# New step orders on four engines of a delta-rule attention kernel: GpSimd's round cut elsewhere, taps, projections and level work interleaved differently

## The chip, the cores and the metric

The kernel runs on the 8 NeuronCores of one Trainium2 chip. Every core computes 128 of the 1024 output rows (2 sequences of 512 tokens); nothing is exchanged between cores. The metric is the device time of the slowest core in microseconds (us).

## The reference, cut to what matters

A layer norm, then a gated delta-rule attention over 16 heads and a Hadamard-rotated feed-forward block, both added to the input:

```python
q = _short_conv(hidden @ q_w, q_conv_w)        # 4 taps, then silu; k and v likewise
gk = -exp(A_log) * softplus(hidden @ f_w1 @ f_w2 + dt_bias)
beta = sigmoid(hidden @ b_w)
def step(S, inp):                              # one token, per head
    S = S * exp(g_t)[..., None]
    err = v_t - einsum('bhk,bhkv->bhv', k_t, S)
    S = S + b_t[..., None, None] * (k_t[..., None] * err[..., None, :])
    return S, einsum('bhk,bhkv->bhv', q_t, S)
o = o * rsqrt(mean(o * o) + EPS) * o_norm_w * sigmoid(hidden @ g_w1 @ g_w2 + g_b2)
x = x + o.reshape(B, T, H * Dv) @ o_w + ffn(xn)
```

## The kernel before, in words

Heads are worked in 8 groups (0 to 7) of 2. For each group the token recurrence is turned into blocks of 128 tokens: a triangular system is inverted in 7 levels (runs of 1, 2, 4, ... 64 tokens), then a scan over 4 chunks carries the state. All of it is fp32.

Each engine's program is a list of *steps*, written out by hand: `first_steps` (the start), `body` (one round, run 7 times by `iterations`) and `last_steps` (the end). In round i the body works on four groups at once: b = i+1 (projections and taps begin), m = i (scores and levels begin), s = i-1 (levels end, scan of chunks 0 and 1), f = i-2 (end of the scan, output). Engines meet through semaphores alone, and each engine goes through its list strictly in order, so a step that waits holds up all steps behind it on that engine. No scheduler changes the order. The steps that matter here, with their lines:

- GpSimd (POOL): `first_scales` (L349 to L353) begins a group's decay scaling; `scale(g, l)` (L369 keys with queries, L373 keys, L378 totals) goes from level l-1 to l, and for l > 1 waits for `scores(g, l-1)` of TensorE, which waits for the first two instructions of the scale before. `scale(g, 1)` waits for VectorE's `pair_products(g)` instead. `root` (L333), `output_root` (L337), `spread_queries` (L384) and `spread_blocks` (L394; waits for `update_r(g, 4)`) stand between them.
- TensorE (PE): `project_*` (L486), `scores(g, l)` (L516, L524, L527), `x_product` (L559) and `r_product` (L574) of a level, `sums_of_products` (L670), `turn_half`, `x_half`, `r_half` (L593 to L611), `pair_scores` (L495), `spread_c` (L544), and the scan: `scan_u` (L638), `scan_out` (L652; L657 and L659 for the last chunk), `scan_state` (L620).
- ScalarE (ACT): everything that leaves PSUM through an activation: `k_out`, `q_out`, `v_out` (L975, L977, L990), `x_out` (L1096), `u_out` (L1062), `keys_out`, `silu`, squares, softplus, exponentials.
- VectorE (DVE): the taps (`conv_q`, `conv_k`, `conv_v`, all L1312), `products` (L1454), `turn_sums`, `level_masks` (L1369, L1371), `update_r` (L1425), `turn_r` (L1405), `scaled_v` (L1491), `norm_sums`, `normalize` (L1508, L1510), `begin_r` (L1396), `pair_products` (L1349), `diagonal` (L1338), `next_state` (L1446), `right_side` (L1430), `gated`, `add_out`.

`x_product(s, 3)` needs `turn_r(s, 3)`, which needs `update_r(s, 2)`, which needs `r_product(s, 2)`. `normalize(f)` needs `output_root(f)`. `scan_u(f, 3)` needs `right_side(f, 3)`, which needs `scan_state(f, 3)`. In the last steps the feed-forward blocks (`ffn_gate_up`, L767) fill the gaps of the last group's scan.

Of the kernel before, what the change touches and what calls it, by code (L numbers as in the profile page):

```python
# [95 lines left out]
def program(nc, io, sb, ps, names):  # L96
# [173 lines left out]
    with nc.Block() as block:  # L270
# [47 lines left out]
        def _(pool):  # L318
# [81 lines left out]
            def first_steps():  # L400

                first_scales(0)
                scale(0, 1)
                scale(0, 2)
                scale(0, 3)
                scale(0, 4)
                scale(0, 5)
                root(0)
                scale(0, 6)
                spread_queries(0)  # L410
                spread_blocks(0)
                scale(0, 7)
                first_scales(1)
                scale(1, 1)
                scale(1, 2)
                scale(1, 3)
                scale(1, 4)

            def body(b, m, s, f):
                if m is not None:  # L420
                    scale(m, 5)
                    root(m)
                    spread_queries(m)
                    scale(m, 6)
                    spread_blocks(m)
                    scale(m, 7)
                if b is not None:
                    first_scales(b)
                if s is not None:
                    output_root(s)  # L430
                if b is not None:
                    scale(b, 1)
                    scale(b, 2)
                    scale(b, 3)
                    scale(b, 4)

            def last_steps():

                output_root(LAST)
# [6 lines left out]
        def _(pe):  # L446
# [339 lines left out]
            def first_steps():  # L786

                low_rank(1)
                project_k(0, 0)
                project_k(0, 1)  # L790
                project_q(0)
                low_rank(0)
                beta_logits()
                project_g(0, 0)
                project_g(0, 1)
                sums_of_products(0)
                project_g(1, 0)
                project_g(1, 1)
                pair_scores(0)
                scores(0, 1)  # L800
                project_k(1, 0)
                project_k(1, 1)
                spread_c(0)
                scores(0, 2)
                project_v(0, 0)
                project_q(1)
                x_product(0, 1)

            def body(b, m, s, f):
# [10 lines left out]
                if f is not None:  # L820
                    scan_state(f, 3)
                    scan_u(f, 3)
                if s is not None:
                    r_product(s, 2)
                    project_gate(s)
                    scores(s, 4)
                    x_product(s, 3)
                if f is not None:
                    scan_out(f, NCH - 1)
                if m is not None:  # L830
                    sums_of_products(m)
                if s is not None:
                    r_product(s, 3)
                    scores(s, 5)
                    turn_v(s, 0)
                    turn_v(s, 1)
                    x_product(s, 4)
# [19 lines left out]
                if m is not None:  # L857
                    pair_scores(m)
                if s is not None:
                    scan_out(s, 0)  # L860
                if m is not None:
                    spread_c(m)
                if s is not None:
                    scan_state(s, 1)
                if m is not None:
                    scores(m, 1)
                if b is not None:
                    project_k(b, 1)
                if m is not None:
                    project_v(m, 0)  # L870
                if s is not None:
                    scan_u(s, 1)
                if m is not None:
                    scores(m, 2)
# [10 lines left out]
            def last_steps():  # L885

                r_product(7, 1)
                scores(7, 3)
                project_v(7, 1)
                scan_u(6, 2)  # L890
                scores(7, 4)
                scan_out(6, 2)
                x_product(7, 2)
                scan_state(6, 3)
                scan_u(6, 3)
                project_gate(7)
                scores(7, 5)
                r_product(7, 2)
                x_product(7, 3)
                r_product(7, 3)  # L900
                x_product(7, 4)
                turn_v(LAST, 0)
                r_product(LAST, 4)
                scores(LAST, 6)
                turn_v(LAST, 1)
                x_product(LAST, 5)
                scan_out(6, NCH - 1)
                r_product(LAST, 5)
                turn_keys(LAST)
                turn_half(LAST)  # L910
                x_half(LAST)
                r_half(LAST)
                ffn_rotate()
                scan_u(LAST, 0)
                scan_out(LAST, 0)
                ffn_gate_up(0, 1)
                scan_state(LAST, 1)
                ffn_gate_up(2, 3)
                scan_u(LAST, 1)
                ffn_gate_up(4, 5)  # L920
# [4 lines left out]
                turn_o(LAST - 1)  # L925
                scan_out(LAST, 2)
                scan_state(LAST, 3)
                scan_u(LAST, 3)
                out_product(LAST - 1)
# [11 lines left out]
        def _(act):  # L941
# [212 lines left out]
            def first_steps():  # L1154

                decay_scales()
                k_out(0, 0)
                q_out(0)
                low_rank_out(1)
                k_out(0, 1)  # L1160
                low_rank_out(0)
                decay_softplus(0, 0)
                decay_softplus(0, 1)
                decay_out(0)
                beta_out()
                silu("k", k_s[0 % 2], 0)
                silu("q", q_s, 0)
                key_square(0)
# [3 lines left out]
                k_out(1, 0)  # L1172
                v_out(0, 0)
                k_out(1, 1)
                q_out(1)
                x_out(0, 1)
                silu("q", q_s, 1)
                silu("k", k_s[1 % 2], 1)

            def body(b, m, s, f):  # L1180
                if s is not None:
                    v_out(s, 1)
                    x_out(s, 2)
                if m is not None:
                    query_square(m)
                    key_square(m)
                if f is not None:
                    u_out(f, 3)
                if s is not None:
# [638 lines left out]
```

How the kernel before makes its waits and increments, by code:

```python
def wait(eng, sem, value):  # L85
    if value > 0:
        eng.wait_ge(sem, value)
# [182 lines left out]
        @block.sync  # L271
# [9 lines left out]
            def loads(b, m, s, f):  # L281
# [15 lines left out]
                    wait(sp, sem["out_ready"], s - 1)  # L297
                    sp.dma_start(wc[s % 2][:, :], io["o_w"][s * P:(s + 1) * P, :])\
                      .then_inc(sem[f"c_rows_loaded{s % 2}"], 16)
                if s == 1:
                    sp.dma_start(sb["d"][:, KT * INTER:2 * KT * INTER], io["w_gate"]).then_inc(sem["gate_loaded"], 16)
                    sp.dma_start(sb["d"][:, 0:KT * INTER], io["w_up"]).then_inc(sem["up_loaded"], 16)
                if s == GROUPS - 1:
                    sp.wait_ge(sem["r_prod"], product(s, SMALL))
                    sp.dma_start(w_down, io["w_down"]).then_inc(sem["down_loaded"], 16)
            iterations(loads, range(-1, GROUPS + 2))
            sp.wait_ge(sem["acc_added"], GROUPS)
            sp.wait_ge(sem["ffn_added"], 1)
            sp.dma_start(io["out"], acc[:, :]).then_inc(sem["stored"], 16)
            sp.wait_ge(sem["stored"], 16)
# [1 line left out]
        @block.gpsimd  # L317
# [5 lines left out]
            pool.memset(zeroed, 0.0).then_inc(sem["zeroed"], 1)
            pool.wait_ge(sem["filled"], 3)
            pool.wait_ge(sem["var"], 1)
# [2 lines left out]
            def root(g):  # L329
                pool.wait_ge(sem["ss_step"], g + 1)
                wait(pool, sem["vn_ready"], PAIR * (g - 1))
                wait(pool, sem["rq_ready"], 2 * (g - 1))
```

## Time and profile before

| | us |
|---|---|
| median of 3 runs | 420.49 (419.66 to 426.0) |
| the profiled execution | 419.23 |
| its slowest core, core 5, first to last instruction (the span) | 417.4 |
| its other cores | 410.0 to 416.4 |
| around the span | 1.8 |

On core 5 PE is busy 357.4 us (86% of the span), POOL 254.6, DVE 247.5 and ACT 204.6. PE has 8504 matmul records, most of them tiny (32x32 weights with 16 columns). The profile gives PE's granted clock as a share of full speed: 1.00 is the 2.4 GHz level, and a stretch at half of it is the 1.2 GHz level. A row of the timeline merges equal instructions that follow each other; what stands in square brackets is the idle time before it and what ended that.

### The profile page before, as it was taken

The numbers are of one execution on the slowest core, as the hardware profiler recorded it, in microseconds if no ns is written. First come the engines' busy times: TensorE is split into PE (matmuls) and PEld (weight loads), VectorE is DVE, ScalarE is ACT, GpSimd is POOL, SyncE is SP. The second block draws the span as 40 slices with busy tenths as digits, with TensorE's granted clock in tenths as the row PEclk, the third lists the DMA queues.
The fourth block names the chain that finished last, engine by engine and source line by source line (L and its number), as shares of the span: only waits on it lengthen the run. The fifth ranks groups of instructions, "written<-read, shape, count | busy, mean of one in ns | idle before, by whom it ended". The sixth has DMA issues, their size and how long they took to land. (4 is left out here: it accounts for less than half of the span.)

```text
span 417.4 us, 19436 instructions; the slowest of 8 cores (410.0 to 417.4 us)
## 1 busy us (share of the span) xinstructions
PE 357.4 (86%) x8504; PEld 260.6 (62%) x8504; DVE 247.5 (59%) x630; ACT 204.6 (49%) x398; POOL 254.6 (61%) x233
## 2 busy tenths in 40 slices
PE   1737779998889888989999998988998979879986
PEld 1422446766666656567657766676656767668874
DVE  3066487358945884685477646784167746374273
ACT  2293555456654665465545645555446532242421
POOL 3008538894889487955885578656685588774000
PEclk9997965999999999995999699978699586985999
DMA  7202020000090004000300030002000020000200
GB/s 212 90 0 104 3 67 5 2 4 4 5 312 22 4 5 131 2 5 4 131 2 4 5 127 6 3 5 68 2 2 4 5 68 2 28 5 4 101 2 13
DMA packets 5412, 16.32 MB, mean 39 GB/s; under 512 B 848, under 2 KB 1744, under 8 KB 4944
## 3 DMA queue, kind: packets, MB, share of 16 engines
q1 hardware_dynamic: 4464, 14.48, 10.5%
q8 instruction: 67, 1.10, 1.0%
q10 hardware_dynamic: 864, 0.60, 0.6%
q14 instruction: 17, 0.14, 0.1%
HBM read 14.94 MB, written 0.13 MB: 36 GB/s over the span
## 5 line engine op out<-in xcount | busy, mean ns | idle before, releaser
L369 POOL TENSOR_TENSOR kq<-kq,level_matrices 128x640 f32<-128x640 f32 x48 | 67.9, 1414 | 65.8 <-PE ps L516 63.3
L373 POOL TENSOR_TENSOR k<-k,level_matrices 128x512 f32<-128x512 f32 x48 | 59.1, 1230 | 0.0
L486 PE MATMUL ps<-xnT,wa 128*128 128x131 f32 (+1 forms) x128 | 42.7, 472 | 1.5 <-ACTq L979 1.5
L1312 DVE SCALAR_TENSOR_TENSOR v<-level_matrices,wb,v 128x511 f32<-128x511 f32 (+2 forms) x48 | 41.5, 917 | 1.2 <-ACT level_matrices L977 1.2
L1312 DVE SCALAR_TENSOR_TENSOR k<-level_matrices,wa,k 128x511 f32<-128x511 f32 (+2 forms) x48 | 36.7, 801 | 7.3 <-ACT level_matrices L977 5.9
L574 PEld LDWEIGHTS ps<-r_q,level_matrices 32*32 32x32 f32 x2048 | 24.6, 122 | 20.5 <-issue 12.4
L516 PEld LDWEIGHTS ps<-kq,k 128*32 128x32 f32 x2048 | 22.4, 117 | 17.5 <-issue 8.7
L349 POOL TENSOR_TENSOR kq<-k,a 128x1024 f32<-128x1024 f32 x8 | 19.0, 2370 | 23.3 <-ACT q L1012 23.3
L486 PE MATMUL ps<-xnT,wb 128*128 128x512 f32 x64 | 32.9, 639 | 0.0
L559 PE MATMUL ps<-t_q,level_matrices 32*32 32x16 f32 x2048 | 25.9, 187 | 8.0 <-DVE t_q L1405 7.9
L574 PE MATMUL ps<-r_q,level_matrices 32*32 32x16 f32 x2048 | 28.3, 192 | 4.8 <-ACT level_matrices L1096 2.6
L516 PE MATMUL ps<-kq,k 128*32 128x16 f32 (+1 forms) x2048 | 26.1, 194 | 7.0 <-POOL k L373 5.7
L559 PEld LDWEIGHTS ps<-t_q,level_matrices 32*32 32x32 f32 x2048 | 22.8, 115 | 11.7 <-issue 10.8
L1062 ACT ACTIVATE u<-ps 128x256 f32<-128x256 f32 x32 | 12.2, 382 | 33.1 <-PE ps L638 32.0
L486 PEld LDWEIGHTS ps<-xnT,wa 128*128 128x128 f32 x128 | 20.0, 200 | 13.3 <-issue 12.8
L975 ACT ACTIVATE k<-ps,wa 128x512 f32<-128x512 f32 x16 | 11.0, 687 | 32.2 <-PE ps L486 30.5
L394 POOL TENSOR_TENSOR r_t<-r_q,cst 128x1024 f32<-128x1024 f32 x8 | 15.1, 1892 | 16.1 <-DVE r_q L1425 16.1
L1096 ACT ACTIVATE level_matrices<-ps 128x128 f32<-128x128 f32 x32 | 8.9, 280 | 29.7 <-PE ps L559 27.1
L337 POOL TENSOR_TENSOR tiny<-tiny,powers 128x2 f32<-128x2 f32 x8 | 5.5, 693 | 29.0 <-DVE tiny L1504 29.0
L1498 DVE TENSOR_REDUCE tiny<-oT 128x2 f32<-128x256 f32 x8 | 3.3, 418 | 32.5 <-ACT oT L1072 32.5
L369 POOL TENSOR_TENSOR kq<-kq,a 128x640 f32<-128x640 f32 x8 | 15.4, 1929 | 11.2 <-DVE pairs L1349 11.2
L638 PEld LDWEIGHTS ps<-rhs,r_t 128*128 128x128 f32 x96 | 13.8, 193 | 11.1 <-DVE rhs L1430 7.0
(165 smaller groups left out, 847.5 us busy)
## 6 DMA issues: line engine op xcount, KB each, us to landing
wa<-in_rows_a SPq DMA_DIRECT2D x8, 652.0 KB, 6.2
wb<-in_rows_b SPq DMA_DIRECT2D x8, 392.0 KB, 3.1
wc<-in_o_w SPq DMA_DIRECT2D x8, 256.0 KB, 3.5
d<-in_w_gate SPq DMA_DIRECT2D x1, 1024.0 KB, 7.3
d<-in_w_up SPq DMA_DIRECT2D x1, 1024.0 KB, 10.0
level_matrices<-in_w_down SPq DMA_DIRECT2D x1, 1024.0 KB, 6.0
small<-in_small_w SPq DMA_DIRECT2D x1, 280.0 KB, 6.2
k_hat<-in_x SPq DMA_DIRECT2D x2, 128.0 KB, 3.3
```

The source lines that it names most:

```text
L349: pool.tensor_tensor(kq_heads[:, :, 0:SEQ], by_head(k_s[p][:, :]), a_heads[:, :, 0:SEQ], ALU.mult)\
L369: pool.tensor_tensor(second, second, before[:, :, 0].unsqueeze(2).broadcast_to([P, n, run]), ALU.mult)\
L373: pool.tensor_tensor(first, first, keys_before.unsqueeze(3).broadcast_to([P, PAIR, SEQ >> l, run]), ALU.mult).then_inc(sem["scaled"], 1)
L394: pool.tensor_tensor(r_t[g % 2][:, :].rearrange("p (c n i) -> p c n i", c=BLK, n=NQ), r_q[:, :].rearrange("p (c i) -> p c i", c=BLK).unsqu ...
L486: last = pe.matmul(out, w[:, w_at:w_at + P], src[:, k, first:] if kts > 1 else src[:, :], start=(k == 0), stop=(k == kts - 1))
L516: last = pe.matmul(out[quad(n)], keys[:, quad(n)], columns[:, :, quad(n)].rearrange("p b (n two s) -> p b n two s", two=2, s=1 << l)[:, :, ...
L559: last = pe.matmul(x_small[quad(n), QH * cc:QH * (cc + 1)], in_blocks(at_q[l])[quad(n), cc, :], halves(t[quad(n), cc, :], l, 0), start=Tru ...
L574: last = pe.matmul(ru_small[quad(n), QH * cc:QH * (cc + 1)], in_blocks(x_q[l])[quad(n), cc, :], halves(in_blocks(r_q)[quad(n), cc, :], l, ...
L638: last = pe.matmul(seq_b[:, e * P:(e + 1) * P], key_block(r_t[p], e, c), rows, start=True, stop=True)
L975: act.activation(dst, src, ACT.Copy, scale=taps[:, e * TAPS + HALO:e * TAPS + TAPS])\
L1062: act.activation(u_s[:, :], seq_b, ACT.Copy).then_inc(sem["ub_ready"], 1)
L1312: dve.scalar_tensor_tensor(y, x, taps[:, at:at + 1], y, ALU.mult, ALU.add)\
```

## The change

The steps are the same on each engine, 96, 378, 258 and 361 of them on POOL, PE, ACT and DVE, with the same instructions and waits. Their order differs. The core of the diff, for POOL's body:

```diff
             def body(b, m, s, f):
+                if s is not None:
+                    scale(s, 2)
...
+                    spread_queries(s)
+                    root(s)
+                    scale(s, 6)
+                    spread_blocks(s)
+                    scale(s, 7)
                 if m is not None:
-                    scale(m, 5)
-                    root(m)
-                    spread_queries(m)
-                    scale(m, 6)
-                    spread_blocks(m)
-                    scale(m, 7)
-                if b is not None:
-                    first_scales(b)
-                if s is not None:
-                    output_root(s)
+                    first_scales(m)
+                if f is not None:
+                    output_root(f)
```

On POOL the round is cut between levels 1 and 2 where it was cut between 4 and 5; in the stream that comes of it, `spread_queries` and `root` change places, and in the last group `root` goes ahead of level 5. ACT's round is cut before `o_out` and `decay_softplus`; in its stream `decay_out` moves up to just behind `x_out(m, 1)`, the squares go beside their silus, `u_out(s, 0)` goes ahead of `keys_out`, and `q_out` ahead of `x_out(m, 1)`. In the start PE drops `low_rank(1)` from the head of its list and puts `project_v(0, 0)` ahead of `scores(0, 2)`; DVE puts `pair_products(0)` behind `key_sums(0)` and `diagonal(0)`. In the end `ffn_gate_up(0, 1)` goes ahead of `scan_u(7, 0)`, and `turn_o(6)` up to behind it. In the following pieces lines of the changed kernel stand 4 lower on PE and 1 lower on DVE than before.

PE, round 3, the second half, before (L686 is turn_o, L486 with wa are projections, L495 pair_scores, L652 scan_out, L544 spread_c, L620 scan_state, L516 scores):

```order
L686 MATMUL ps<-cst,o_raw 128x128 x2
L486 MATMUL ps<-f1T,wa 128x512
L495 MATMUL ps<-pairs,ones 32x160 x4
L652 MATMUL ps<-u,k_hat 128x128 x2
L544 MATMUL ps<-r_q,ones 32x256 x4
L620 MATMUL ps<-state,kq 128x128 x2
L516 MATMUL ps<-kq,k 32x16 x12
L516 MATMUL ps<-kq,k 32x2x16 x4
```

And the same place of PE in the changed kernel, from turn_o to project_k(b, 1):

```order
L682 MATMUL ps<-cst,o_raw 128x128 x2
L482 MATMUL ps<-f1T,wa 128x512
L540 MATMUL ps<-r_q,ones 32x256 x4
L491 MATMUL ps<-pairs,ones 32x160 x4
L648 MATMUL ps<-u,k_hat 128x128 x2
L512 MATMUL ps<-kq,k 32x16 x12
L512 MATMUL ps<-kq,k 32x2x16 x4
...
L616 MATMUL ps<-state,kq 128x128 x2
L482 MATMUL ps<-xnT,wa 128x512 x2
```

`spread_c(m)` now stands ahead of `pair_scores(m)`, and `scan_state(s, 1)` behind `scores(m, 1)` instead of ahead of it.

DVE in the same half of the round, before (L1490 and L1491 are scaled_v, L1337 and L1338 diagonal, then normalize, pair_products twice, begin_r):

```order
L1491 TENSOR_TENSOR vn<-ps,tiny 128x512
L1338 TENSOR_TENSOR aq_q<-sums,cst 128x64
L1508 TENSOR_TENSOR tiny<-tiny 128x2
L1510 TENSOR_TENSOR o_raw<-o_raw,tiny 128x256
L1349 TENSOR_TENSOR pairs<-k,kq 128x512
L1349 TENSOR_TENSOR pairs<-k,kq 128x128
L1396 TENSOR_TENSOR r_q<-coef,cst 128x256
```

DVE at that place in the changed kernel:

```order
L1490 TENSOR_TENSOR vn<-ps,tiny 128x512
L1507 TENSOR_TENSOR tiny<-tiny 128x2
L1509 TENSOR_TENSOR o_raw<-o_raw,tiny 128x256
L1395 TENSOR_TENSOR r_q<-coef,cst 128x256
L1348 TENSOR_TENSOR pairs<-k,kq 128x512
L1348 TENSOR_TENSOR pairs<-k,kq 128x128
L1337 TENSOR_TENSOR aq_q<-sums,cst 128x64
```

`begin_r(m)` moved from behind `pair_products(m)` to ahead of it, still behind `normalize(f)`; `diagonal(m)` moved behind both.

DVE early in the round, between right_side(f, 3) and turn_sums, before (the taps of v, update_r(s, 2), turn_r(s, 3), products(m), the third tap):

```order
L1430 TENSOR_TENSOR rhs<-vn,ps 128x256
L1312 SCALAR_TENSOR_TENSOR v<-level_matrices,wb,v 128x511 x2
L1312 SCALAR_TENSOR_TENSOR v<-level_matrices,wb,v 128x510 x2
L1425 TENSOR_TENSOR r_q<-r_q,ps 128x32x4
L1405 STREAM_TRANSPOSE t_q<-r_q 128x256
L1454 TENSOR_TENSOR squares<-q,k 128x256
L1312 SCALAR_TENSOR_TENSOR v<-level_matrices,wb,v 128x509 x2
```

DVE at that place in the changed kernel:

```order
L1429 TENSOR_TENSOR rhs<-vn,ps 128x256
L1311 SCALAR_TENSOR_TENSOR v<-level_matrices,wb,v 128x511 x2
L1453 TENSOR_TENSOR squares<-q,k 128x256
L1311 SCALAR_TENSOR_TENSOR v<-level_matrices,wb,v 128x510 x2
L1424 TENSOR_TENSOR r_q<-r_q,ps 128x32x4
L1404 STREAM_TRANSPOSE t_q<-r_q 128x256
L1311 SCALAR_TENSOR_TENSOR v<-level_matrices,wb,v 128x509 x2
```

`products(m)` moved up between the first and the second tap of v, ahead of `update_r(s, 2)` and `turn_r(s, 3)`.

## Rows read from the trace of the kernel before

**Rows 1.** Cores: span and mean granted clock.
```profile
core 5: 417.4 us, clock 0.880
core 6: 410.0 us, clock 0.929
```
**Rows 2.** Waits, core 5: total us, times, longest.
```profile
POOL kq L369 <- PE ps L516: 63.3, 21, 9.3
PE ps L516 <- POOL k L373: 5.7, 9, 1.3
```
**Rows 3.** Windows of rounds 2 to 6 (length; busy, count of each engine; PEclk; DMA).
```profile
95.50:137.40 41.90, 37.71 (x1049) 27.39 (x1050) 29.64 (x73) 24.23 (x47) 31.82 (x28) 1.00 0.25 85
137.40:180.00 42.60, 37.70 (x1050) 27.32 (x1049) 29.05 (x74) 24.36 (x47) 31.76 (x28) 1.00 0.11 35
180.00:224.20 44.20, 41.09 (x1050) 30.04 (x1049) 27.75 (x74) 24.25 (x47) 31.29 (x28) 0.88 0.10 33
224.20:268.40 44.20, 41.09 (x1050) 30.03 (x1049) 28.84 (x74) 24.35 (x47) 31.23 (x28) 0.88 0.10 34
268.40:316.40 48.00, 43.82 (x1049) 31.86 (x1048) 27.85 (x74) 24.46 (x47) 31.35 (x28) 0.82 0.05 17
```
**Rows 4.** Timeline of PE, second half of round 3, then the next round's first.
```profile
157.22 0.68 PE L527 MATMUL ps<-kq,k 128*64 128x64 f32 x8
...
169.70 0.71 PE L620 MATMUL ps<-state,kq 128*128 128x128 f32 x4
171.04 0.75 PE L516 MATMUL ps<-kq,k 128*32 128x16 f32 x64 [0.63 <-POOL k L373]
...
179.97 0.61 PE L638 MATMUL ps<-rhs,r_t 128*128 128x128 f32 x4
```
**Rows 5.** Timeline of POOL, the same half.
```profile
157.77 1.89 POOL L394 TENSOR_TENSOR r_t<-r_q,cst 128x1024 f32<-128x1024 f32 x1 [1.97 <-DVE r_q L1425]
...
165.35 0.69 POOL L337 TENSOR_TENSOR tiny<-tiny,powers 128x2 f32<-128x2 f32 x1
167.58 1.95 POOL L369 TENSOR_TENSOR kq<-kq,a 128x640 f32<-128x640 f32 x1 [1.54 <-DVE pairs L1349]
169.49 1.50 POOL L373 TENSOR_TENSOR k<-k,a 128x512 f32<-128x512 f32 x1
```
**Rows 6.** Timeline of DVE, the same half.
```profile
166.27 0.42 DVE L1510 TENSOR_TENSOR o_raw<-o_raw,tiny 128x256 f32<-128x256 f32 x1
166.62 0.89 DVE L1349 TENSOR_TENSOR pairs<-k,kq 128x512 f32<-128x512 f32 x2
167.42 0.42 DVE L1396 TENSOR_TENSOR r_q<-coef,cst 128x256 f32<-128x256 f32 x1
```
**Rows 7.** Timeline of PE, first half of round 3, and one row of round 5.
```profile
144.49 0.71 PE L638 MATMUL ps<-rhs,r_t 128*128 128x128 f32 x4 [0.51 <-DVE rhs L1430]
...
147.90 1.02 PE L559 MATMUL ps<-t_q,level_matrices 32*32 32x16 f32 x64 [0.72 <-DVE t_q L1405]
...
235.20 1.05 PE L559 MATMUL ps<-t_q,level_matrices 32*32 32x16 f32 x64
```
**Rows 8.** Timeline of DVE, first half of round 3.
```profile
144.35 2.73 DVE L1312 SCALAR_TENSOR_TENSOR v<-level_matrices,wb,v 128x511 f32<-128x511 f32 x4
...
147.68 1.16 DVE L1454 TENSOR_TENSOR squares<-q,k 128x256 f32<-128x256 f32 x1
148.76 2.22 DVE L1312 SCALAR_TENSOR_TENSOR v<-level_matrices,wb,v 128x509 f32<-128x509 f32 x2
```
**Rows 9.** Timeline of PE, the start.
```profile
48.34 1.13 PE L486 MATMUL ps<-xnT,wa 128*128 128x131 f32 x8 [1.46 <-ACTq L979]
...
51.55 1.27 PE L574 MATMUL ps<-r_q,level_matrices 32*32 32x16 f32 x64 [1.42 <-ACT level_matrices L1096]
```
**Rows 10.** Timeline of PE, the end: scan_out(7, 0) and one feed-forward block.
```profile
390.81 0.71 PE L652 MATMUL ps<-u,k_hat 128*128 128x128 f32 x4 [0.54 <-ACT u L1062]
391.36 1.95 PE L767 MATMUL ps<-kq,d 128*128 128x128 f32 x16
```

More of the change, by code:

```diff
@@ L821, in body @@
                     scan_state(f, 3)
+                if s is not None:
+                    r_product(s, 2)
+                if f is not None:
                     scan_u(f, 3)
                 if s is not None:
-                    r_product(s, 2)
+                    scores(s, 4)
                     project_gate(s)
-                    scores(s, 4)
                     x_product(s, 3)
-                if f is not None:
-                    scan_out(f, NCH - 1)
                 if m is not None:
@@ L835, in body @@
                     turn_v(s, 0)
+                if f is not None:
+                    scan_out(f, NCH - 1)
+                if s is not None:
+                    x_product(s, 4)
                     turn_v(s, 1)
-                    x_product(s, 4)
                 if b is not None:
@@ L861, in body @@
                 if m is not None:
[L862 removed]
+                    scores(m, 1)
                 if s is not None:
                     scan_state(s, 1)
[L865 to L866 removed]
                 if b is not None:
                     project_k(b, 1)
[L869 to L870 removed]
                 if s is not None:
@@ L873, in body @@
                 if m is not None:
+                    project_v(m, 0)
                     scores(m, 2)
@@ L885, in last_steps @@
             def last_steps():
+                scan_u(6, 2)
                 r_product(7, 1)
@@ L1606, in body @@
                 if s is not None:
+                    conv_v(s, 2)
+                    update_r(s, 2)
+                    turn_r(s, 3)
                     conv_v(s, 3)
+                    level_masks(s, 4)
+                    update_r(s, 3)
+                    level_masks(s, 5)
+                    turn_r(s, 4)
                 if m is not None:
@@ L1627, in body @@
                 if s is not None:
+                    level_masks(s, 6)
                     scaled_v(s, 1)
-                if m is not None:
-                    diagonal(m)
                 if f is not None:
@@ L1633, in body @@
                 if m is not None:
+                    begin_r(m)
                     pair_products(m)
-                    begin_r(m)
+                    diagonal(m)
+                if s is not None:
+                    next_state(s, 0)
+                if m is not None:
                     level_masks(m, 0)
                 if s is not None:
-                    next_state(s, 0)
                     right_side(s, 1)
+                if f is not None:
+                    gated(f)
                 if m is not None:
```

245 lines of the change are left out of this document (117 added, 128 removed).

## The prediction, made before the changed kernel ran

> **What bounds the kernel now.** I read the cores first, then the windows of the rounds, the waits, and last the timelines of TensorE (PE), GpSimd (POOL) and VectorE (DVE) in one round, each row with what the instruction waited for. The cores show that the slowest, core 5, is also the one with the lower granted clock, 0.880 beside 0.929 on core 6, which needs 7.4 us less [rows 1]. So the time is that of PE at the clock it is granted. The windows say the same by round: rounds 2 and 3 take 41.90 and 42.60 us at full clock with 37.7 us of PE busy, rounds 4 and 5 take 44.20 at 0.88, round 6 takes 48.00 at 0.82 [rows 3]. PE lacks some 4 to 5 us of being busy throughout at full clock and 3.1 at 0.88; POOL is busy for 32 us. PE is the bound for most of a round, and the question is who sets its few waits. The largest wait of POOL, 63.3 us on the scores, hurts nobody by itself; PE's wait for POOL's scaled keys is 5.7 us in nine places [rows 2].
>
> The timeline tells where a wait reaches the end of the round. In the second half of round 3, r_product(s, 4) ends where scores(s, 6) begins, at T = 157.22, and scores(m, 1) begins at 171.04, after 0.63 of waiting for POOL [rows 4]. Between them runs a chain on POOL and DVE: update_r, spread_blocks (157.77), two scalings, output_root (165.35) [rows 5], normalize (166.27) and pair_products (166.62) on DVE [rows 6], then scale(m, 1), whose first instruction waits 1.54 for the pairs and whose two parts of 1.95 and 1.50 end as scores(m, 1) starts [rows 5]. T + 13.82 is thus set by that chain and not by PE. From 171.04 PE runs without a wait for 8.93 to the next round's start at 179.97 [rows 4], so a later scores(m, 1) lengthens the round one for one. In the first half PE waits 0.51 for rhs before scan_u(f, 3) and 0.72 for t_q before x_product(s, 3) [rows 7]; both end on DVE, which is then in its taps [rows 8].
>
> **The change part by part**, against the profiled execution of 419.23 us, which is its span of 417.4 and 1.8 around it; the median of the three runs shown is 1.26 above it.
>
> *POOL.* Its list is cut elsewhere, but the stream that comes of it is the old one, except that spread_queries and root change places and root precedes level 5 in the last group. Both lie in POOL's waits of 3 us each (63.3 over 21) [rows 2]. Cost 0; if that cover is short, the 0.69 of an instruction of root's kind [rows 5].
>
> *Second half, rounds 2 to 6.* On DVE, begin_r comes between normalize and pair_products. Its row lasts 0.42 and neighbours overlap by some 0.07 (166.27 to 166.62), so pair_products and with it scale(m, 1) move back by 0.35 [rows 6]; behind that wait on POOL stand only the two other parts of the scale, which are late with it. On PE, scan_state(s, 1) of 0.71 now follows scores(m, 1) instead of preceding it [rows 4]. Before, it lay in the time PE would have waited anyway; now PE reaches scores(m, 1) 0.71 earlier, waits 0.63 + 0.71 + 0.35 = 1.69 there, and does scan_state afterwards, where nothing covers it: 0.71 less the overlap of its start with its neighbour, 0.6. Queued behind the wider wait are scan_state, project_k(b, 1) and all of the round's last 8.93 us. Together 0.95 a round, 4.75 for five. Bounds: 0 each, if POOL's chain comes forward by as much (diagonal, which went behind pair_products, no longer stands in DVE's way), to 1.1 each (0.42 + 0.71 whole).
>
> *First half, rounds 2 to 6.* scan_u(f, 3) now follows r_product(s, 2) on PE, and its wait of 0.51 is covered [rows 7]. But x_product(s, 3) needs turn_r(s, 3) of DVE, and ahead of this DVE now has products(m): 1.16 in its row with POOL active beside it [rows 8], and no less than the 0.42 of another product of 128x256 [rows 6]. The taps show what POOL does to DVE: 2.73 for four merged ones starting at 144.35, that is 1.37 for two, and 2.22 for two beside a scaling [rows 8]. So t_q comes 0.4 to 1.2 later, and another 0.85 (2.22 less 1.37) when taps ahead of it are slowed likewise, less up to 0.51 that PE gains by not waiting for rhs: 0 to +1.6, taken as +0.5, since the taps at 144.35, which are those that products(m) now goes between, are the unslowed ones. That holds in the full-clock rounds, two of five on core 5 [rows 3]. At half clock x_product(s, 3) has no wait at all (235.20) [rows 7], and taking away other waits gives back 0.25; three such rounds. Sum 2 × 0.5 − 3 × 0.25 = +0.25.
>
> By the Trainium skill, "SBUF — State Buffer", section "Who interferes with whom", a DVE instruction with two SBUF inputs and a GpSimd instruction that reads SBUF exclude each other, and whoever comes second waits for the whole of the first. The taps' rows agree in kind, 2.22 against 1.37 [rows 8]. By the rule alone each displaced tap would sit out a whole scaling, about 1 us more in every full-clock round, an estimate of 2 us on the total; the sum does not use it.
>
> *ScalarE.* decay_out moves ahead of u_out(s, 2), and u_out(s, 0) ahead of keys_out. scan_out(f, 2), which waits for the former, stands three steps behind its scan_u on PE, a projection among them; I cost this at 0, and at up to 0.54 a round, the wait for u that the end shows [rows 10], if the cover is short.
>
> *Round 7* has no new group whose scores begin, but the same DVE list: +0.35.
>
> *Start.* project_v(0, 0) goes ahead of scores(0, 2) and ACT's q_out ahead of x_out(m, 1), where PE now waits 1.46 for q_out and 1.42 for x_out [rows 9]. Against this, pair_products(0) stands behind key_sums(0) and diagonal(0). −1.0, about a third of 2.88; bounds −1.5 and +1.6.
>
> *End.* One feed-forward block of 1.95 stands ahead of scan_u(7, 0) instead of behind it. The wait of 0.54 before scan_out(7, 0) [rows 10] gets longer cover later and shorter cover here: 0, bounds −1.5 and +2.
>
> Sum: −1.0 + 4.75 + 0.25 + 0.35 + 0 = +4.35, so 423.6 against the profiled execution; the same offset on the median gives 424.8. I predict 424.0, between them.
>
> **The rivals.**
>
> *Faster: PE gives back every wait.* If the new order brings each operand in time, what goes is 0.51 in seven rounds (3.6), 0.63 in five (3.2), 0.72 in five (3.6) [rows 4, 7], 2.9 at the start [rows 9] and 0.5 at the end [rows 10]: 13.8, which gives 405.4. For it speaks that PE is the bound and has only such small waits; against it, that begin_r and scan_state are moved to the wrong side of the chain. It decides if scale(m, 1) begins at least 1.7 us earlier, counted from T, than I have it.
>
> *Slower: the wider wait before scores(m, 1) costs the clock.* PE would stand still for 1.69 us there in each round instead of 0.63. If the granted clock then falls to the 1.2 GHz level for one stretch more per round, the price is that between rounds 2 and 3 and rounds 4 and 5, 44.20 against 41.90 to 42.60, about 2.0 a stretch [rows 3]: five give +10 on top of 4.35, 433.6. For it: every later round is at a lower share, so the clock does fall within rounds; against it: rounds 2 and 3 hold full clock with 4 to 5 us of waits. It decides once the fall occurs in two or more rounds that were free of it.
>
> The Trainium skill, "TensorE: Matmul & The Clock Gate", section "What's actually happening", holds that the throttled state is the default and that activity releases it; the profile agrees that the clock is at two levels, and what it does at this wait no row of before shows.
>
> *No effect.* The POOL stream is the old one, and if the second half's price is zero (its lower bound) the rest sums to −0.4: 418.8 against the profile, 420.1 against the median.
>
> **How the numbers follow.** The forecast gets 0.48; its own range is 420.5 to 428.5, the second half alone taking it from 419 to 424.6 with the other terms at their values, and the first half and start adding up to 4. Faster gets 0.20, since the waits are many and small and I may have mistaken which of them binds; the clock 0.12; no effect 0.20. About 2% is what a measurement of this kernel can tell from no change, 412.1 and 428.9 here. So faster 0.20, within 0.68, slower 0.12. The range 408 to 432 takes in the slower half of the faster rival's spread and the nearer part of the slower one's; about 0.10 and 0.07 lie beyond its ends.
>
> **What would show it.** In the profile after, full-clock rounds of about 43.0 to 44.0; PE's wait before scores(m, 1) near 1.7 with scan_state behind it; DVE in the order normalize, begin_r, pair_products and scale(m, 1) 0.35 later after T than 10.36 (167.58 − 157.22); no wait before scan_u(f, 3); one of 1.1 to 1.9 before x_product(s, 3). Wrong if scores(m, 1) starts less than 13.5 after T, if rounds at full clock fall under 41.5, or if the share of clock differs by more than 0.03 on core 5.

## The result, and the profile after

The changed kernel takes 431.95 us (429.29 to 432.56, four runs); the ratio to the kernel before is 1.027, with a 95% interval of 1.0196 to 1.0345. It is slower by 2.7%, where 424.0 and about 1% were forecast. The range of 408 to 432 still holds the time, by 0.05 us, which says nothing for the working. Executions in which one die was disturbed are left out of every ratio and mean here; where one execution is left, no interval is given.

The time is that of the slowest core, which varies with the clock it happens to get. For comparing kernels the mean span of the eight cores is steadier: 412.6 us before (42 executions, most within 1 us) and 425.4 after (4), so 12.8 more. The cores of the profiled execution, span and granted clock:

```profile
core 0: 430.1 us, clock 0.876
...
core 5: 425.6 us, clock 0.880
core 6: 429.2 us, clock 0.891
```

Core 5 has the clock it had before and takes 8.2 us longer; core 6 goes from 0.929 to 0.891 and takes 19.2 longer [rows 1]. So there are two losses, of time and of clock. A granted clock of 0.880 over 425.6 us means 2 × 0.120 × 425.6 = 102 us at the 1.2 GHz level. This half-clock time, as a mean over the cores, rises from 77 us to 96. In round 2 a core of the changed kernel without any takes 42.5 us (cores 0 and 6) and a core with 10.2 us of it 44.7, so one us costs about 0.2; PE's idle time in that round is then 3.5 to 3.9 us instead of 4.8 to 5.0. By this estimate the rise of 19 us makes some 4 of the 12.8.

By section, from PE's rows (start of r_product(s, 1) in one round to that in the next; mean of the eight cores of the profiled execution, which is 14.2 us longer than the one before):

| | before | after | difference | forecast |
|---|---|---|---|---|
| start | 52.8 | 52.3 | −0.5 | −1.0 |
| round 1 | 43.7 | 45.3 | +1.7 | 0 |
| rounds 2 to 6 | 217.6 | 226.5 | +8.9 | +5.0 |
| round 7 | 42.6 | 44.7 | +2.1 | +0.35 |
| end | 56.0 | 58.1 | +2.0 | 0 |

In the seven rounds PE's idle time grows from 29.9 us a core to 37.0 and its busy time, with the same instructions, from 274.0 to 279.5.

The windows of rounds 2 to 4 of core 5 (length; busy time and count of PE, weight loads, DVE, ACT, POOL; granted clock; DMA):

```profile
95.94:140.51 44.57, 40.95 (x1048) 29.99 (x1049) 30.88 (x73) 24.41 (x49) 31.12 (x28) 0.89 0.27 80
140.51:185.51 45.00, 41.25 (x1049) 30.03 (x1048) 30.87 (x74) 24.40 (x48) 31.20 (x29) 0.89 0.10 33
185.51:231.29 45.78, 40.77 (x1049) 30.28 (x1048) 30.61 (x74) 24.28 (x48) 31.77 (x29) 0.89 0.10 32
```

No round of this core is free of half clock now, where rounds 2 and 3 were [rows 3]. Round 4, at the clock of the old round 4, is 1.6 us longer as well, but 1.55 of that is a stop of PE without a wait, shown below, which the old round 4 has not. Round 2 over the cores shows the loss of time by itself: without half clock it took 41.7 to 41.8 us before and takes 42.2 and 42.8 now; with 10.2 us of half clock it took 43.5 and 43.8 and takes 44.5 to 45.2.

The second half of round 3 on PE; T, where r_product(s, 4) ends, is 161.79:

```profile
161.79 0.68 PE L523 MATMUL ps<-kq,k 128*64 128x64 f32 x8
...
176.15 0.75 PE L512 MATMUL ps<-kq,k 128*32 128x16 f32 x64 [1.52 <-POOL k L373]
176.83 0.71 PE L616 MATMUL ps<-state,kq 128*128 128x128 f32 x4
...
185.51 0.61 PE L634 MATMUL ps<-rhs,r_t 128*128 128x128 f32 x4
```

scores(m, 1) starts at T + 14.36 (13.82 before [rows 4], 14.17 forecast) after a wait of 1.52 (0.63; 1.69 forecast); from there the round runs 9.36 (8.93; 9.53 forecast). Together 0.97, where 0.95 was forecast. But this round of before is one of its quickest. Over all second halves at full clock in rounds 2 to 6, from T to the next round's start, before takes 23.02 us (31 of the 40) and the changed kernel 23.70 (24 of them): 0.68 more. On DVE and POOL the same place reads:

```profile
166.71 2.24 DVE L1501 TENSOR_TENSOR tiny<-tiny 128x2 f32<-128x2 f32 x1
168.98 0.66 DVE L1503 TENSOR_SCALAR tiny<-tiny 128x2 f32<-128x2 f32 x1
...
171.17 0.43 DVE L1509 TENSOR_TENSOR o_raw<-o_raw,tiny 128x256 f32<-128x256 f32 x1
171.51 0.42 DVE L1395 TENSOR_TENSOR r_q<-coef,cst 128x256 f32<-128x256 f32 x1
171.85 0.89 DVE L1348 TENSOR_TENSOR pairs<-k,kq 128x512 f32<-128x512 f32 x2
```
```profile
166.59 2.34 POOL L349 TENSOR_TENSOR kq<-k,a 128x1024 f32<-128x1024 f32 x1
...
172.81 1.83 POOL L369 TENSOR_TENSOR kq<-kq,a 128x640 f32<-128x640 f32 x1 [2.20 <-DVE pairs L1348]
```

scale(m, 1) begins at T + 11.02 where 10.71 was forecast. begin_r makes 0.34 of that (171.51 to 171.85); the rest lies ahead of it, where normalize ends at T + 9.81 instead of 9.47 [rows 4, 6]. Before, norm_sums and scaled_v(s, 1) read:

```profile
163.67 0.42 DVE L1498 TENSOR_REDUCE tiny<-oT 128x2 f32<-128x256 f32 x1 [4.75 <-ACT oT L1072]
164.12 0.26 DVE L1502 TENSOR_TENSOR tiny<-tiny 128x2 f32<-128x2 f32 x1
164.41 0.66 DVE L1504 TENSOR_SCALAR tiny<-tiny 128x2 f32<-128x2 f32 x1
164.98 0.68 DVE L1491 TENSOR_TENSOR vn<-ps,tiny 128x512 f32<-128x512 f32 x1
```

norm_sums now starts earlier after T, but its product (L1501) stands beside first_scales and takes 2.24 us instead of 0.26, so that it ends at T + 7.85 in both kernels. What makes normalize late is that level_masks(s, 6), which was done before norm_sums, now stands behind it: scaled_v(s, 1) starts 0.50 after the end of norm_sums (169.64 to 170.14), where it followed at once, and diagonal(m), which left the place behind it, gives back only some 0.3.

The first half of round 4, on PE and on DVE:

```profile
190.78 0.72 PE L555 MATMUL ps<-t_q,level_matrices 32*32 32x16 f32 x64 [0.77 <-DVE t_q L1404]
191.43 0.71 PE L616 MATMUL ps<-state,kq 128*128 128x128 f32 x4
192.45 0.73 PE L570 MATMUL ps<-r_q,level_matrices 32*32 32x16 f32 x64 [0.31 <-ACT level_matrices L1093]
193.10 0.71 PE L634 MATMUL ps<-rhs,r_t 128*128 128x128 f32 x4
...
196.40 0.71 PE L555 MATMUL ps<-t_q,level_matrices 32*32 32x16 f32 x64 [0.91 <-DVE t_q L1404]
197.09 0.85 PE L666 MATMUL ps<-squares,ones 128*32 128x384 f32 x8
197.88 0.59 PE L570 MATMUL ps<-r_q,level_matrices 32*32 32x16 f32 x48
200.02 0.41 PE L570 MATMUL ps<-r_q,level_matrices 32*32 32x16 f32 x16 [1.55 <-issue]
```
```profile
193.84 0.42 DVE L1453 TENSOR_TENSOR squares<-q,k 128x256 f32<-128x256 f32 x1
...
200.49 0.29 DVE L1424 TENSOR_TENSOR r_q<-r_q,ps 128x128 f32<-128x128 f32 x1 [1.42 <-PE ps L570]
201.69 0.42 DVE L1374 COPY level_matrices<-ps 128x256 f32<-128x256 f32 x1 [0.91 <-PE ps L520]
202.03 0.44 DVE L1377 COPY aq<-ps 32x64 f32<-32x64 f32 x2
202.67 0.45 DVE L1404 STREAM_TRANSPOSE t_q<-r_q 128x256 f32<-128x256 f32 x1 [0.20 <-issue]
```

scan_u(f, 3) no longer waits for rhs, but r_product(s, 2) waits 0.31 for x_out(s, 2) in its stead, and x_product(s, 3) 0.91 for t_q (0.72 before [rows 7]; 1.1 to 1.9 forecast). On DVE stands a wait that the prediction has no term for: level_masks(s, 5) (L1374) waits for scores(s, 5), and turn_r(s, 4), ready at 200.8, starts at 202.67 behind it. PE does not wait for it in this round: x_product(s, 4) starts at 204.32, straight behind scan_out(f, 3).

### The profile page after: what moved, and what is told of

Read it like the earlier page. It is cut to its first block, busy times and chain, and to the rows that moved or that the text cites. A ratio compares the mean times of both kernels' runs of the same rounds, so it can differ in the third digit from the quotient of the medians.

```text
span 430.1 us, 19435 instructions; the slowest of 8 cores (424.0 to 430.1 us)
## 1 busy us (share of the span) xinstructions
PE 360.9 (84%) x8504; PEld 260.8 (61%) x8504; DVE 257.0 (60%) x630; ACT 203.1 (47%) x397; POOL 253.9 (59%) x233
## 4 chain that ended last, share of the span: by engine, by line
PE 32%; DVE 8%; ACT 8%; issue 7%; POOL 6%; DVEq 0%; ACTq 0%; POOLq 0%
PE ps L482 6%; POOL kq L369 3%; POOL k L373 3%; PE ps L555 2%; PE ps L570 2%; PE ps L674 2%; DVE v L1311 2%; PE ps L512 2%; PE ps L523 2%; DVE tiny L1501 2%; PE ps L763 2%; PE ps L520 1%; PE ps L634 1%; ACT L1009 1%; PE ps L616 1%
## 5 line engine op out<-in xcount | busy, mean ns | idle before, releaser
L369 POOL TENSOR_TENSOR kq<-kq,level_matrices 128x640 f32<-128x640 f32 x48 | 71.4, 1488 | 70.4 <-PE ps L512 66.4
L373 POOL TENSOR_TENSOR k<-k,level_matrices 128x512 f32<-128x512 f32 x48 | 58.0, 1209 | 0.0
L482 PE MATMUL ps<-xnT,wa 128*128 128x131 f32 (+1 forms) x128 | 45.4, 494 | 3.5 <-DMA cst<-in_consts 2.4
L1311 DVE SCALAR_TENSOR_TENSOR v<-level_matrices,wb,v 128x511 f32<-128x511 f32 (+2 forms) x48 | 43.8, 954 | 0.3 <-DVE aq_q L1370 0.2
L1311 DVE SCALAR_TENSOR_TENSOR k<-level_matrices,wa,k 128x511 f32<-128x511 f32 (+2 forms) x48 | 33.7, 752 | 13.3 <-ACT level_matrices L974 12.0
L555 PE MATMUL ps<-t_q,level_matrices 32*32 32x16 f32 x2048 | 26.9, 190 | 12.5 <-DVE t_q L1404 11.7
L555 PEld LDWEIGHTS ps<-t_q,level_matrices 32*32 32x32 f32 x2048 | 24.0, 120 | 18.2 <-issue 17.2
L349 POOL TENSOR_TENSOR kq<-k,a 128x1024 f32<-128x1024 f32 x8 | 18.8, 2345 | 25.8 <-ACT a L1051 25.8
L1093 ACT ACTIVATE level_matrices<-ps 128x128 f32<-128x128 f32 x32 | 9.0, 280 | 44.0 <-PE ps L555 41.7
L1429 DVE TENSOR_TENSOR rhs<-vn,ps 128x256 f32<-128x256 f32 x24 | 10.1, 422 | 23.1 <-PE ps L616 23.1
L1424 DVE TENSOR_TENSOR r_q<-r_q,ps 128x128 f32<-128x128 f32 x32 | 9.1, 283 | 24.1 <-PE ps L570 23.9
L482 PE MATMUL ps<-f1T,wa 128*128 128x512 f32 x32 | 18.9, 680 | 1.9 <-DVEq L1460 0.8
```

The lines of the kernel that those rows point to most:

```text
L349: pool.tensor_tensor(kq_heads[:, :, 0:SEQ], by_head(k_s[p][:, :]), a_heads[:, :, 0:SEQ], ALU.mult)\
L369: pool.tensor_tensor(second, second, before[:, :, 0].unsqueeze(2).broadcast_to([P, n, run]), ALU.mult)\
L373: pool.tensor_tensor(first, first, keys_before.unsqueeze(3).broadcast_to([P, PAIR, SEQ >> l, run]), ALU.mult).then_inc(sem["scaled"], 1)
L482: last = pe.matmul(out, w[:, w_at:w_at + P], src[:, k, first:] if kts > 1 else src[:, :], start=(k == 0), stop=(k == kts - 1))
L555: last = pe.matmul(x_small[quad(n), QH * cc:QH * (cc + 1)], in_blocks(at_q[l])[quad(n), cc, :], halves(t[quad(n), cc, :], l, 0), start=Tru ...
L1311: dve.scalar_tensor_tensor(y, x, taps[:, at:at + 1], y, ALU.mult, ALU.add)\
```

## The experiments

Each kernel does all of the computation; only orders differ. "Mean span" is over cores and executions, and is to be held against 412.6 before and 425.4 after; half-clock time is twice the share of clock that is missing, times the span, as above.

| label | kernel | mean span | half clock | ratio to before |
|---|---|---|---|---|
| x1 | changed, second half back | 428.5 | 97 | 1.046 (1.036 to 1.056) |
| x2 | changed, first half back | 425.3 | 88 | 1.036 (1.031 to 1.042) |
| x3 | changed, ACT's round back | 425.0 | 96 | 1.030 (1.026 to 1.034) |
| x4 | changed, start and end back | 423.6 | 90 | 1.032 (1.024 to 1.039) |
| z1 | before, the two moves | 419.1 | 79 | 1.013 (1.007 to 1.020) |
| z2 | before, PE's first half | 410.2 | 72 | 0.995 (0.990 to 1.000) |
| z3 | before, products moved up | 412.4 | 76 | 1.000 (0.994 to 1.005) |
| z4 | before, start and end | 415.3 | 84 | 1.009 (1.004 to 1.015) |
| w1 | before, DVE's first half | 433.4 | 106 | none (one execution) |
| w2 | before, DVE's second half | 414.9 | 78 | 1.003 (0.997 to 1.008) |
| w3 | before, rest of PE, ACT's round | 412.8 | 77 | none (one execution) |
| w4 | changed, the two moves back | 419.8 | 89 | 1.015 (1.010 to 1.020) |
| y5 | changed, masks and root back | 421.0 | 87 | 1.020 (1.007 to 1.032) |
| y9 | changed, three parts back | 415.6 | 89 | 1.012 (1.007 to 1.017) |
| y6 | before, PE's first half, start | 410.4 | 76 | 0.995 (0.990 to 1.001) |
| y8 | as y6, project_gate early | 427.8 | 121 | 1.044 (1.029 to 1.059) |
| p1 | changed, level_masks(s, 5) back | 420.2 | 84 | 1.018 (1.012 to 1.024) |
| p2 | before, root and spread_queries | 423.4 | 88 | 1.027 (1.020 to 1.033) |

**Whole halves undone.** Four kernels undo one part of the change each.

```diff
-PE, DVE: changed order from project_k(b, 0) / behind turn_r(s, 5)
+PE, DVE: the order of before there
```


> The changed kernel with the second half of each round (from project_k(b, 0) on PE and behind turn_r(s, 5) on DVE) in the order of before; the first half, ScalarE, GpSimd, start and end stay as changed. Theory A (the second half costs 0.95 a round by its own waits, and the clock falls for reasons of the first half): PE's wait before scores(m, 1) returns to about 0.6, rounds 2 to 6 shorten by 0.9 to 1.1 each, the mean half-clock time of a core stays near the changed kernel's 100 us, and the time is about 6 us under the changed kernel's (425 to 427). Theory B (the wider wait before scores(m, 1) is what costs the clock): half-clock time returns to about 77 us a core and the time to 421 to 423.


```diff
-PE, DVE: changed order up to project_k(b, 0) / turn_r(s, 5)
+PE, DVE: the order of before there
```


> The changed kernel with the first half of each round (up to project_k(b, 0) on PE and turn_r(s, 5) on DVE) in the order of before. Theory A: the first half's own waits cost little (0.2 to 0.5 a round), but its order is what costs the clock: half-clock time falls from 100 to about 80 us a core, the time by 4 to 8 us. Theory B: the clock stays as it is (95 us or more of half clock) and the time falls by less than 3 us. In both the wait before scores(m, 1) stays near 1.5.


```diff
-ACT: changed body
+ACT: body of before, cut at decay_softplus(b, 0)
```


> The changed kernel with ScalarE's round in the order of before (its start and end as changed). Theory A: ScalarE's order costs nothing, the time stays within 2 us of the changed kernel. Theory B: u_out(s, 0) ahead of keys_out, q_out ahead of x_out(m, 1) and decay_out ahead of u_out(s, 2) cost some 0.3 a round and by that 2 to 4 us in all.


```diff
-PE, ACT, DVE: changed first_steps, last_steps
+PE, ACT, DVE: those of before
```


> The changed kernel with the start and the end of PE, ScalarE and DVE in the order of before; the seven rounds as changed. Theory A: the changed end costs 2.0 us (58.1 against 56.0 from the last round's r_product to the end) and the changed start saves 0.5, so the time falls by about 1.5 us, half-clock time by about 3. Theory B: the end's 2 us are the clock's state handed down by the rounds; then they stay and the time rises by 0.5.

In x1 both theories fell: it is even slower, with as much half clock. In x2 the half clock falls to 88 and the time not at all, which fits neither theory whole. The orders of the engines fit each other, and half of one with half of another makes new waits. In x1 PE (core 4) waits 7.8 us for ScalarE before projections that take over a PSUM bank; by the orders, because scan_u(s, 1) stands late on PE again while ACT's list has u_out(s, 1) ahead of k_out(b, 1). In x2 DVE (core 5) waits for root:

```profile
PE ps L482 <- ACTq L979: 7.8, 7, 1.1
```
```profile
DVE vn L1488 <- POOL tiny L333: 12.4, 7, 1.8
```

ACT's round costs nothing (x3, theory A). In x4 the time falls by 1.8, near theory A's 1.5, but the end section does not: it takes 58.3 us with the old list. So parts were next added to the kernel before.

**Parts added to the kernel before.**

```diff
-scan_state(s, 1)
 scores(m, 1)
+scan_state(s, 1)
...
+begin_r(m)
 pair_products(m)
-begin_r(m)
```


> The kernel before with two of the change's moves alone: on PE scan_state(s, 1) behind scores(m, 1), on DVE begin_r(m) ahead of pair_products(m). Theory A (the prediction's term): PE's wait before scores(m, 1) grows from 0.6 to 1.6, a round without half clock from 42.3 to 43.2, the mean span by 5 to 7 us, and half-clock time stays near 77 us a core. Theory B (the wider wait alone brings the lower clock): half-clock time rises to 95 us or more and the span by 10 us or more. Theory C: the moves alone cost nothing (under 2 us), as other steps fill the wait.

Theory A: +6.5 us. By section rounds 2 to 6 rise by 5.0, beside the forecast's 4.75; the end takes 1.5 more. Half-clock time stays (79 to 77), so theory B, the clock rival, falls for this wait. Its waits on core 4 (total, times, longest):

```profile
PE ps L516 <- POOL k L373: 7.4, 8, 1.6
...
PE ps L620 <- DVE state L1446: 4.5, 7, 0.7
```

The second row is new: scan_state(s, 2) now waits too, since the whole chain from scan_state(s, 1) is late. The forecast's sum has no such wait, and a second half at full clock takes 1.56 more here, not 0.95. In the changed kernel scan_u(s, 1) stands earlier, and that wait does not occur in the round shown above.

```diff
-scan_u(f, 3)
 r_product(s, 2)
-project_gate(s)
+scan_u(f, 3)
 scores(s, 4)
+project_gate(s)
 x_product(s, 3)
...
```


> The kernel before with the changed order of PE's first half alone (r_product(s, 2) ahead of scan_u(f, 3), scores(s, 4) ahead of project_gate(s), scan_out(f, 3) and turn_v(s, 1) later). Theory A: the wait before scan_u(f, 3) (0.5) is replaced by one of 0.3 to 0.6 before r_product(s, 2) on ScalarE's x_out(s, 2), no net gain; the dense work comes later behind a longer stretch of small matmuls, and half-clock time rises to 90 us or more, the span by 3 to 5 us. Theory B (the prediction's): 0.3 to 0.5 a round are gained, the span falls by 2 to 3 us, the clock stays.

Theory B's number, 2.4 us less, but not by its way. PE's idle time in the seven rounds is 31.0 us a core, where it was 29.9; its busy time falls from 274.0 to 268.0, and half clock by 5 us. The gain is one of clock, which neither theory forecast.

```diff
 conv_v(s, 1)
+products(m)
 conv_v(s, 2)
 update_r(s, 2)
 turn_r(s, 3)
-products(m)
```


> The kernel before with products(m) on DVE moved up between the first and the second tap of v, and nothing else. Theory A: x_product(s, 3)'s wait grows by 0.3 to 0.4 (products lasts 0.42 there, beside no POOL work), the span by 1 to 2 us with the clock unchanged. Theory B: nothing is lost (under 1 us), as sums_of_products is no longer late. Theory C: the taps are slowed by POOL and the span grows by 4 us or more.

Theory B: no effect.

```diff
-PE, ACT, DVE: first_steps, last_steps of before
+PE, ACT, DVE: the changed ones
```


> The kernel before with the changed start and end on PE, ScalarE and DVE, its rounds as before. Theory A: the start to the first round's r_product falls by 0.5 us, the part behind the last round's rises by 2, net 1 to 2 us slower. Theory B: the end's 2 us belong to the rounds' phase and clock, so only the start's 0.5 shows, and the time is equal or slightly shorter.

More than theory A's 1 to 2: 2.7 us, with 7 more of half clock. In the profile's sections the start is −0.5 and the end +3.1. But the end goes with the clock there and not with the list: the old list takes 56.0 us with 9.4 of half clock (before) and 57.9 with 13.9 (z2), the changed one 58.1 with 13.8 (the changed kernel) and 59.1 with 14.9 (here), and PE's waits in it are 6.7 us before and 6.3 in the changed kernel.

```diff
 update_r(s, 3)
+level_masks(s, 5)
 turn_r(s, 4)
+turn_sums(m)
 scaled_v(s, 0)
+key_sums(m)
...
```


> The kernel before with VectorE's changed order between update_r(s, 3) and update_r(s, 4) alone: level_masks(s, 5) ahead of turn_r(s, 4), turn_sums(m) and key_sums(m) behind it. Theory A (level_masks(s, 5) waits for scores(s, 5) and holds turn_r(s, 4) up): x_product(s, 4) waits, r_product(s, 4) and with it the chain to scores(m, 1) come 0.5 to 0.8 later, and the mean span of the cores rises by 3 to 5 us over before's 413.0. Theory B: PE has other work there, under 1 us.

Over 20 us more, beyond both theories: turn_sums(m) reads its sums from the bank that turn_v(s, 1) needs, and with turn_sums late PE waits there (core 4):

```profile
PE ps L678 <- DVEq L1461: 15.7, 7, 4.1
```

The change avoids this by moving turn_v(s, 1) behind x_product(s, 4).

```diff
-level_masks(s, 6)
 norm_sums(f)
+level_masks(s, 6)
...
+gated(f)
 join_pairs(m)
...
```


> The kernel before with VectorE's changed order behind turn_r(s, 5) alone, except that begin_r(m) stays behind pair_products(m): level_masks(s, 6) behind norm_sums(f), next_state(s, 0) ahead of level_masks(m, 0), gated(f) ahead of join_pairs(m). Theory A: level_masks(s, 6), now held up by norm_sums(f), delays nothing and the mean span stays within 1 us of 413.0. Theory B: it holds up what needs the last level's masks, 0.3 to 0.7 a round, 2 to 5 us.

2.3 us more, the lower end of theory B. The path is that of the rows above, with normalize late.

```diff
+scan_u(s, 1)
 project_v(m, 0)
-scan_u(s, 1)
...
+ACT: changed body
```


> The kernel before with PE's changed second half except scan_state(s, 1) (spread_c(m) ahead of pair_scores(m), scan_u(s, 1) ahead of project_v(m, 0)) and ScalarE's changed round. Theory A: no cost (within 1 us of 413.0). Theory B: scan_u(s, 1), which waits for right_side(s, 1), and ScalarE's u_out(s, 1) cost 0.5 a round, 3 to 4 us.

Theory A as far as one execution tells: 412.8.

```diff
+scan_state(s, 1)
 scores(m, 1)
-scan_state(s, 1)
...
 pair_products(m)
+begin_r(m)
```


> The changed kernel with scan_state(s, 1) back ahead of scores(m, 1) and begin_r(m) back behind pair_products(m), all else as changed. Theory A (the two moves cost in the changed kernel what they cost in the one before): the mean span falls from 425.3 by about 6 us to 419 to 420 and half-clock time stays at 90 to 100 us a core. Theory B (parts are not additive): the fall is under 3 us. Theory C (the wide wait costs the clock in this kernel): half-clock time falls under 82 us and the span by 9 us or more.

Theory A: 5.6 us less. The two moves cost nearly the same in both kernels. What was left had to be in DVE's first half.

**The rest of the loss.**

```diff
-level_masks(s, 5)
 turn_r(s, 4)
-turn_sums(m)
 scaled_v(s, 0)
+level_masks(s, 5)
...
+root(s)
 spread_queries(s)
-root(s)
```


> The changed kernel with VectorE between conv_v(s, 3) and turn_r(s, 5) in the order of before (turn_sums early, level_masks(s, 5) behind scaled_v(s, 0)) and with it GpSimd's root ahead of spread_queries, since scaled_v(s, 0) waits for root; all else as changed. Theory A (this group makes the 5 us that the two moves, PE's first half, the ends and VectorE's second half leave unexplained, partly through half-clock time): the mean span falls from 425.3 to 419 to 421 and half-clock time from 100 to under 90 us. Theory B (the group fits the rest of the new order and costs nothing): within 1.5 us of 425.

Theory A: 4.4 us less.

```diff
 y5, and
+scan_state(s, 1)
 scores(m, 1)
-scan_state(s, 1)
...
+PE, ACT, DVE: last_steps of before
```


> The kernel of y5 with scan_state(s, 1) and begin_r(m) back as well, and the end of PE, ScalarE and VectorE in the order of before. What is left of the change: PE's first half, scan_u(s, 1) and spread_c on PE, ScalarE's round, VectorE's second half, products early, the start. Theory A (terms add): 413.0 - 2.7 + 1.9 + 0 - 0.5 gives 411 to 413 as mean span, half-clock time under 80 us. Theory B (something else in the new order still costs): 415 or more.

Theory B: 415.6, 3.0 more than before. The end section is back at 56.4, yet half-clock time stays at 89. PE's idle time in the rounds is within 1 us of that before (30.2 us a core and 29.9, from PE's rows); the 12 us more of half clock are about 2.4 of the 3.0, by the estimate of 0.2.

```diff
 update_r(s, 3)
-level_masks(s, 5)
 turn_r(s, 4)
+level_masks(s, 5)
```


> The changed kernel with level_masks(s, 5) on VectorE back behind turn_r(s, 4), one place later, and nothing else. Theory A (the wait for scores(s, 5) in front of turn_r(s, 4) is what that group costs): the mean span falls from 425.4 by 3 to 5 us, as with the whole group back (421.0). Theory B (it is the later turn_sums(m) and key_sums(m)): within 1.5 us of 425.4.

Theory A's number: one exchange of neighbours takes away 5.2 us, as much as the group (4.4, with errors near 1). Windows of rounds 2 to 4 of core 5:

```profile
93.97:136.32 42.35, 37.27 (x1048) 26.98 (x1049) 30.84 (x73) 24.28 (x49) 31.73 (x29) 1.00 0.25 84
136.32:181.54 45.22, 40.73 (x1049) 29.54 (x1048) 30.50 (x74) 24.27 (x48) 30.76 (x29) 0.89 0.10 33
181.54:224.98 43.44, 37.48 (x1050) 26.98 (x1049) 30.75 (x74) 24.27 (x48) 31.40 (x29) 1.00 0.11 34
```

Two of the three rounds are at full clock again; in round 2 that holds for all eight cores, where the changed kernel has two. Of idle time it takes away little: PE has 36.2 us a core in the seven rounds instead of 37.0, while its busy time falls from 279.5 to 273.4. Round 2 at full clock takes the same with and without the exchange (core 0: 42.23 in the changed kernel, 42.25 here). So the exchange acts by the clock far more than by the wait that theory A named. Round 1 loses its whole excess (43.7).

```diff
-root(s)
 spread_queries(s)
+root(s)
```


> The kernel before with one change on GpSimd: spread_queries(s) ahead of root(s) in the rounds. Theory A: spread_queries waits for level_masks(s, 4), root comes behind it, and scaled_v(s, 0) on VectorE, which waits for root, is held up by 1.5 us a round and with it update_r(s, 4); the mean span rises from 412.6 by 4 to 9 us. Theory B (the prediction's): both lie in GpSimd's waits, within 1 us.

Theory A, and more than it: 10.8 us. DVE on core 0 waits for root, which it did not before:

```profile
DVE vn L1492 <- POOL tiny L333: 10.6, 6, 1.8
```

In the changed kernel this wait is nearly gone (0.3 us in all on core 0); by the orders, because level_masks(s, 4), for which spread_queries waits, comes earlier on DVE, ahead of turn_sums. No run of the changed kernel takes the exchange on POOL back alone.

**A version of its own.**

```diff
 before, and PE's first half as in z2
+PE, ACT, DVE: changed first_steps
```


> The kernel before with the two parts of the change that came out in its favour: PE's first half and the start of PE, ScalarE and VectorE. Theory A (they add): mean span 409 to 410, ratio 0.990 to 0.996. Theory B: the start's gain is taken back in round 1; as PE's first half alone, 410 to 411.

Theory B: 410.4, the same as z2 alone within the noise. The best version is z2, half a per cent under the kernel before.

```diff
 y6, and
+project_gate(s)
 x_product(s, 2)
...
-project_gate(s)
```


> The kernel of y6 with project_gate(s) moved on PE ahead of x_product(s, 2), into the wait of 0.75 before it. Theory A: the 0.7 us of dense work fills that wait, 0.5 to 0.7 a round are gained (mean span 405 to 407) and half-clock time does not rise. Theory B: the gain is taken back in the next waits (x_out(s, 2), t_q), under 1 us.

Both theories fell: 17 us more than y6. project_gate takes over the bank that v_out(s, 1) reads, and PE (core 4) waits for ScalarE there, two us each time:

```profile
PE ps L486 <- ACTq L983: 16.0, 8, 2.3
```

## Why the prediction was wrong

The direction was right, and the main term near in size; the sum was too small by 8 us, because one exchange was not priced, and because the clock was taken to stay as it was.

- **The step that failed** is the first half's list. It names products(m) as the one instruction of DVE that comes ahead of turn_r, and leaves out the exchange of level_masks(s, 5) and turn_r(s, 4), which was in the order to be read. level_masks(s, 5) waits for scores(s, 5), and what is queued behind it is turn_r(s, 4). The exchange costs 5.2 us (p1), the largest single edit beside the two moves (5.6, w4).
- **The clock** is the other half of that step: the sum prices each part by PE's waits and lets the share of clock be. p1 changes PE's idle time by 0.8 us and its busy time by 6.1, and half clock as a whole rose from 77 us to 96.
- **Second half, 0.95 a round.** The path was right, the size near: 0.97 in the round shown, 0.68 over all full-clock second halves. That z1 rises by 5.0 in five rounds is in part luck, as a wait of scan_state(s, 2) is in it. The parts were a little off: scale(m, 1) is 0.66 late, not 0.35, as level_masks(s, 6) stands in front of scaled_v(s, 1); the scaling then is 0.12 shorter.
- **First half, PE.** Half right. The wait before scan_u(f, 3) goes, and r_product(s, 2) gets one of 0.31 for x_out(s, 2), the answer to "what is late next" that was not given. This part gains 2.4 us (z2), but by the clock and not by the wait that the term named: PE's idle time rises by 1.1 there.
- **First half, products.** Taken at +0.5 in a full-clock round; it is 0 (z3). The product itself lasted 0.42, the lower bound, and the third tap, 2.58 beside the scaling, has nobody waiting for it.
- **POOL, cost 0.** Right in the changed kernel as far as DVE's wait for root tells (0.3 us), for the wrong reason: the cover is DVE's new order, not POOL's waits. Alone the exchange costs 10.8 us (p2), where the bound said 0.69.
- **ACT, cost 0.** Right (x3: 0.4).
- **Start −1.0, end 0, round 7 +0.35.** −0.5, +2.0 and +2.1. The two lists together cost 2.7 us (z4), more than the end's bound of +2, but the end section follows its half clock with either list, so its +2.0 is no price of the block that moved; round 1 had no term and lost 1.7, which goes again when level_masks(s, 5) is put back (p1).
- **The rivals.** "Slower" gave 433.6, close to the time, but by a mechanism that did not hold: the wait before scores(m, 1) grew to 1.6 in z1 without any loss of clock. In the changed kernel the same two moves do carry 7 us of half clock (w4). "Faster" and "no effect" are out.
- **The signs.** None of those named for "wrong" came: scores(m, 1) starts at T + 14.36, no round at full clock is under 41.5, and core 5's share of clock is 0.880 in both. The share was watched on the one core that already had the lowest; the mean over the eight fell from 0.907 to 0.883. Rounds at full clock were to take 43.0 to 44.0; round 2 takes 42.2 and 42.8 on the two cores that have it.

By the Trainium skill, "SBUF — State Buffer", section "Who interferes with whom", a DVE instruction with two SBUF inputs sits out a GpSimd instruction that reads SBUF and began first. The trace agrees at L1501: a product of 128x2 issued 0.12 us behind the start of L349 ends 0.02 behind its end. The 2 us that the prediction estimated by that rule for the taps did not reach the time: with products(m) moved alone it is the same (z3).

What stays open: why the changed order gets more half-clock time. Single exchanges bring it back in part (p1 by 12 us, w4 by 7), most parts added to the kernel before hardly raise it (z1 to z3, w2; z4 by 7), and y9 keeps 89 us of it with none of the costly waits. Where it begins is seen: in rounds 2 to 6 of all cores the clock falls 35 times before and 52 times in the changed kernel, and 24 and 34 of these falls lie within 20 us of the start of r_product(s, 1), in the first half, where PE has many small matmuls. That it follows waits there is suggested by w1 and y8, which have the longest such waits and the most half clock (106 and 121), and by z1, whose waits lie in the second half; no run changes that alone.

## What to carry to other kernels

In a hand-ordered program go through every exchange in the order, not only those on the path that one has in mind: for each, what the moved instruction waits for and who stands behind it. A neighbour exchange of an unimportant instruction, which waits for another engine and has something needed behind it, cost 5 us, though the wait itself hardly shows in PE's idle time: so look at busy time and clock of all cores as well as at waits. And an exchange that is free in one set of orders costs 10 us in another (root and spread_queries), so undo parts across all engines at once, or add them singly to the kernel before; undoing half of a matched set shows its own waits.

## What the runs showed that was not expected

The change of clock was worth about a third of the loss by the estimate above, and it is not tied to the size of PE's waits: y9 has about the waits of the kernel before and 12 us more half clock. PE also stops inside runs of small matmuls without any wait that the profile shows: one r_product of 64 stood still for 1.55 us ("issue") after 48 of them in the rows of round 4 above, and the clock fell 0.4 us after it had stopped. In the seven rounds such stops take 6.0 us a core before and 6.6 in the changed kernel, so they do not explain the loss.
